# Block-sparse attention: order of the quads, who copies the chosen blocks, and how values and the output projection are formed

### Which function is being tuned?

```python
def _forward(x, W_Q, W_K, W_V, W_O):
    ...
    Q = heads(x @ W_Q)
    K = heads(x @ W_K)
    V = heads(x @ W_V)
    Qp = Q.reshape(Bx, H, Tr, BM, D).mean(axis=3)
    Kp = K.reshape(Bx, H, Tc, BN, D).mean(axis=3)
    avg_sc = jnp.einsum('bhid,bhjd->bhij', Qp, Kp).mean(axis=(0, 1))
    _, idx = jax.lax.top_k(avg_sc, k)
    ...
    Ksel = Kb[:, :, idx]
    Vsel = Vb[:, :, idx]
    ...
    logits = jnp.einsum('bhtqd,bhtknd->bhtqkn', Qb, Ksel).reshape(Bx, H, Tr, BM, k * BN) * scale
    P = jax.nn.softmax(logits, axis=-1)
    Ob = jnp.einsum('bhtqs,bhtsd->bhtqd', P, Vsel.reshape(Bx, H, Tr, k * BN, D))
    O = Ob.reshape(Bx, H, Nx, D).transpose(0, 2, 1, 3).reshape(Bx, Nx, Ex)
    return O @ W_O
...
x = x + _L1_attn_ref(_layernorm(x, axis=-1), L1_attn_W_Q, L1_attn_W_K, L1_attn_W_V, L1_attn_W_O)
```

### Which lines change?

Keys and values of all tokens are now projected first, and pieces of both are picked, where before the normalised input was picked and the values projected from it; a quad's values are now transposed (four transposes) where they were projected (four products). Quads alternate between the two sequences, so that quads 2f and 2f + 1 use query blocks 4f to 4f + 3. For those of f = 0 the three engines copy four pieces each; GpSimd alone copies the 36 others while the quads run, and it lays out all queries, two of which VectorE laid out before. Of the output, each head's slot is now picked by four VectorE operations on 128 columns (`kept`) before the division, and the output projection is one product where it was four. In the loop, values, output projection (now three quads behind, before two) and maxima come ahead of the transpose of the maxima, the sums and the weighing, and ScalarE takes the values ahead of the transposed maxima.

```diff
...
-        project_out = lambda n: [(("projected", n), "batch" if n % 4 == 3 else "vector")]
+        project_out = lambda n: [(("projected", n), "batch" if n >= self.QUADS - B else "vector")]
...
         for n in range(self.QUADS):
             yield from project("keys", n + 2)
+            yield from project("values", n + 2)
+            yield from project_out(n - 3) if n >= 3 else []
+            yield from maxima(n + 2) if n + 2 < self.QUADS else []
             yield from [(("turn", n + 1), "scalar")] if n + 1 < self.QUADS else []
             yield from [(("sums", n - 1), "vector"), (("out", n - 1), "vector")] if n else []
-            yield from project("values", n + 2)
-            yield from project_out(n - 2) if n >= 2 else []
-            yield from maxima(n + 2) if n + 2 < self.QUADS else []
...
-        yield from project_out(last - 1) + project_out(last)
+        yield from project_out(last - 2) + project_out(last - 1) + project_out(last)
...
     def cut(self, n):
-        return slice(n * P, (n + 1) * P)
-
-    def units(self, n):
-        return slice(4 * (n % 4), 4 * (n % 4) + 4)
+        at = n % 2 * S + n // 2 * P
+        return slice(at, at + P)
 
     def picked_keys(self, n, u):
-        return self.k_picked[:, n // 4, 4 * (n % 4) + u, :, :].rearrange("p s j -> p (s j)")
+        return self.k_picked[:, n % 2, n // 2 * 4 + u, :, :].rearrange("p s j -> p (s j)")
...
         def values(n):
+            if n % 2 == 0:
+                self.wait_picked(pe, n // 2)
             self.wait_free(pe, ("values", n))
             for u in range(4):
-                last = c.mm(self.ring(("values", n))[0:K, u * D:(u + 1) * D],
-                            self.h_picked[:, n // 4, 4 * (n % 4) + u, :, :].rearrange("p s j -> p (s j)"),
-                            c.par("l1a", "wv"))
+                last = c.nc.tensor.transpose(self.ring(("values", n))[0:K, u * D:(u + 1) * D],
+                                             self.v_turned[:, n % 2, n // 2 * 4 + u, :, :].rearrange("p s j -> p (s j)"),
+                                             c.const("ident"))
...
         def maxima(n):
-            if n < 2:
-                pe.wait_ge(self.blocks_by_vector, n + 1)
-            else:
-                pe.wait_ge(self.blocks_by_pool, n - 1)
+            pe.wait_ge(self.blocks_ready, n + 1)
...
         def project(n):
-            self.wait_taken(pe, ("out", n))
             self.wait_free(pe, ("projected", n))
-            rows = self.rows[:, n % 2, :].rearrange("p (u j q) -> p u j q", j=4, q=BLOCK)
-            for j in range(4):
-                last = c.mm(self.ring(("projected", n))[:, 0:P], self.wo_slots[:, j, :], rows[:, :, j, :],
-                            start=(j == 0), stop=(j == 3))
-            last.then_inc(self.ring_filled.semaphore, 1)
+            pe.wait_ge(*self.rows_ready.at(n + 1))
+            c.mm(self.ring(("projected", n))[:, 0:P], c.par("l1a", "wo"),
+                 self.rows[:, n % 2, :]).then_inc(self.ring_filled.semaphore, 1)
...
@@ -1083,19 +1075,20 @@
             shifted(n)
             if n + 2 < self.QUADS and "keys" in self.projects:
                 keys(n + 2)
+            if n + 2 < self.QUADS:
+                values(n + 2)
+            if n >= 3:
+                project(n - 3)
+            if n + 2 < self.QUADS:
+                maxima(n + 2)
             if n + 1 < self.QUADS:
                 turn_peaks(n + 1)
             if n:
                 sums(n - 1)
                 weigh(n - 1)
-            if n + 2 < self.QUADS:
-                values(n + 2)
-            if n >= 2:
-                project(n - 2)
-            if n + 2 < self.QUADS:
-                maxima(n + 2)
         sums(self.QUADS - 1)
         weigh(self.QUADS - 1)
+        project(self.QUADS - 3)
         project(self.QUADS - 2)
         project(self.QUADS - 1)
...
             exponentials(n)
             if n + 2 < self.QUADS:
                 take_keys(n + 2)
+            if n + 2 < self.QUADS:
+                take_values(n + 2)
             if n + 1 < self.QUADS:
                 take_turned(n + 1)
-            if n + 2 < self.QUADS:
-                take_values(n + 2)
...
             self.wait_filled(dve, ("out", n))
+            out = self.ring(("out", n))[:, :].rearrange("p (u j q) -> p j u q", j=4, q=BLOCK)
+            kept = [self.kept[:, j, :].rearrange("p (u q) -> p u q", u=4) for j in range(4)]
+            slots = c.const("slots")
+            c.dve_then(dve, v.tensor_scalar(kept[0], out[:, 0, :, :], slots[:, 0:1], None, ALU.mult))
+            for j in range(1, 3):
+                c.dve_then(dve, v.scalar_tensor_tensor(kept[j], out[:, j, :, :], slots[:, j:j + 1], kept[j - 1],
+                                                       ALU.mult, ALU.add))
+            v.scalar_tensor_tensor(kept[3], out[:, 3, :, :], slots[:, 3:4], kept[2], ALU.mult,
+                                   ALU.add).then_inc(taken, 1)
+            self.wait_taken(dve, ("out", n))
             if n >= 2:
                 self.wait_filled(dve, ("projected", n - 2))
-            shape = [P, 4, 4, BLOCK]
-            inverse = self.inverse[:, n % 2, :].rearrange("p (u q) -> p u q", u=4)
-            spread = lambda ap: ap.rearrange("p (u j q) -> p u j q", j=4, q=BLOCK)
-            v.tensor_tensor(spread(self.rows[:, n % 2, :]), spread(self.ring(("out", n))[:, :]),
-                            inverse.unsqueeze(2).broadcast_to(shape), ALU.mult).then_inc(taken, 1)
+            v.tensor_tensor(self.rows[:, n % 2, :], self.kept[:, 3, :], self.inverse[:, n % 2, :],
+                            ALU.mult).then_inc(self.rows_ready.semaphore, 1)
...
         maxima(1)
         for n in range(self.QUADS):
+            if n >= 3:
+                add_projected(n - 3)
+            if n + 2 < self.QUADS:
+                maxima(n + 2)
             if n:
                 normalise(n - 1)
-            if n >= 2:
-                add_projected(n - 2)
-            if n + 2 < self.QUADS:
-                maxima(n + 2)
         normalise(self.QUADS - 1)
+        add_projected(self.QUADS - 3)
         add_projected(self.QUADS - 2)
         add_projected(self.QUADS - 1)
...
+        self.vk, self.q = c.part(0, 2, N), c.part(2 * N, N)
+        self.of_tokens = c.part(0, 2 * B, S)
...
         for b in range(B):
-            c.mm(c.bank[6 + b][:, :], c.par("l1a", "wk"), self.h[:, b * S:(b + 1) * S]).then_inc(self.k_ready, 1)
+            c.mm(c.bank[6 + b][:, :], c.par("l1a", "wk"), self.h[:, b * S:(b + 1) * S]).then_inc(self.vk_ready, 1)
+        for b in range(B):
+            pe.wait_ge(*self.q_taken.at(b + 1))
+            c.mm(c.bank[4 + b][:, :], c.par("l1a", "wv"), self.h[:, b * S:(b + 1) * S]).then_inc(self.vk_ready, 1)
         pe.wait_ge(self.choice_step, 2)
         self.choose_product([(small[0:NBLK, 64:64 + NBLK], self.means[:, 0, b, :], self.means[:, 1, b, :],
                               b == 0, b == B - 1) for b in range(B)])
@@ -1265,28 +1267,36 @@
...
         pe.wait_ge(*self.q_taken.at(B))
-        pe.wait_ge(self.k_taken, B)
-        for semaphore in self.picked_by.values():
-            pe.wait_ge(semaphore, NBLK)
+        pe.wait_ge(self.vk_taken, 2 * B)
...
-    def copy_chosen(self, engine, copy, slot, done):
-
-        engine.wait_ge(self.choice_step, 4)
-        engine.wait_ge(self.k_taken, B)
-        for i in range(NBLK):
+    def wait_picked(self, pe, fourth):
+
+        if fourth == 0:
+            pe.wait_ge(self.picked_by["vector"], 4)
+            pe.wait_ge(self.picked_by["scalar"], 4)
+        pe.wait_ge(self.picked_by["pool"], 4 + 4 * TOPB * fourth)
+
+    def copy_chosen(self, engine, copy, fourth, slot, done):
+
+        if fourth == 0:
+            engine.wait_ge(self.choice_step, 4)
+            engine.wait_ge(self.vk_taken, 2 * B)
+        for i in range(4 * fourth, 4 * fourth + 4):
             at = i * TOPB + slot
             token = engine.value_load(self.token_words[0:1, at:at + 1], min_val=0, max_val=S - BLOCK)
-            copy(self.picked[:, :, i, slot, :], self.hk[:, :, bass.ds(token, BLOCK)]).then_inc(done, 1)
+            copy(self.picked[:, :, i, slot, :], self.of_tokens[:, :, bass.ds(token, BLOCK)]).then_inc(done, 1)
...
         self.take_queries(act)
-        for b in range(B):
-            act.wait_ge(self.k_ready, b + 1)
-            c.nc.scalar.copy(self.k[:, b * S:(b + 1) * S], c.bank[6 + b][:, :]).then_inc(self.k_taken, 1)
-        self.copy_chosen(act, c.nc.scalar.copy, 1, self.picked_by["scalar"])
+        for i in range(2 * B):
+            act.wait_ge(self.vk_ready, i + 1)
+            at = i % B * S
+            c.nc.scalar.copy(self.vk[:, 1 - i // B, at:at + S],
+                             c.bank[6 + i if i < B else 2 + i][:, :]).then_inc(self.vk_taken, 1)
+        self.copy_chosen(act, c.nc.scalar.copy, 0, 1, self.picked_by["scalar"])
...
         dve.wait_ge(self.choice_product, 3)
```

(77 more changed lines are left out.)

### What did one profiled run look like?

How to read it: one execution, slowest core, us unless ns; L and a number is a source line. 1 busy time by engine, 2 the same in 40 slices (tenths; PEclk the granted TensorE clock), 3 DMA queues, 4 the chain that set the end, 5 groups by cost and what they waited for, 6 DMA issues and landing times.

```text
span 1424.6 us, 18774 instructions
## 1 busy us (share of the span) xinstructions
PE 1295.8 (91%) x6888; PEld 715.8 (50%) x6908; DVE 736.2 (52%) x2022; ACT 505.9 (36%) x1126; POOL 240.9 (17%) x298
## 2 busy tenths in 40 slices
PE   7999999759999999999899799999998855989999
PEld 4764444347645444466466435445554633546443
DVE  5754333424546333766675545434774697335433
ACT  3453222233245122165165155234355221023233
POOL 0224000120103000000000103898233021000000
PEclk9999999969889999999999789999899857887999
DMA  7000110100000100100000000110300010000010
GB/s 273 1 1 23 45 45 0 48 1 3 2 1 0 47 32 0 45 2 2 0 2 1 0 1 1 44 30 1 119 1 1 2 35 18 0 0 1 29 45 15
DMA packets 8266, 32.65 MB, mean 23 GB/s; under 512 B 1296, under 2 KB 2416, under 8 KB 7536
## 3 DMA queue, kind: packets, MB, share of 16 engines
q1 hardware_dynamic: 8176, 31.46, 6.2%
HBM read 30.67 MB, written 0.52 MB: 22 GB/s over the span
## 4 chain that ended last, share of the span: by engine, by line
PE 83%; DVE 7%; issue 6%; ACT 2%; POOL 1%; DVEq 0%; DMA 0%; POOLq 0%; SPq 0%; ACTq 0%
PE bank L212 76%; PE bank L548 3%; DVE arena L1160 1%; PE bank L1704 1%; PE bank L575 1%; POOL arena L3060 1%; PE bank L731 0%; POOL probs L3064 0%; PE bank L1024 0%; DVE arena L1849 0%; DVEq L1279 0%; PE bank L2040 0%; DMA early_params<-in_params_l0a 0%; DVE arena L324 0%; ACT hidden L2158 0%
## 5 line engine op out<-in xcount | busy, mean ns | idle before, releaser
L2617 DVE TENSOR_TENSOR arena<-arena,bank 128x512 f32<-128x512 f32 (+1 forms) x240 | 160.6, 686 | 286.5 <-PE bank L212 168.0
L212 PE MATMUL bank<-arena 128*32 128x16 f32 (+14 forms) x1972 | 255.2, 422 | 50.6 <-ACT probs L3003 14.3
L212 PE MATMUL bank<-h,expert_weights 128*128 128x512 f32 (+1 forms) x536 | 264.5, 598 | 0.0
L212 PE MATMUL bank<-arena,expert_weights 128*128 128x512 f32 (+1 forms) x480 | 237.8, 593 | 0.8
L212 PEld LDWEIGHTS bank<-arena 32*128 32x128 f32 (+5 forms) x1972 | 147.2, 194 | 117.7 <-issue 30.6
L212 PEld LDWEIGHTS bank<-h,expert_weights 128*128 128x128 f32 (+1 forms) x536 | 101.0, 190 | 125.3 <-issue 122.3
L212 PEld LDWEIGHTS bank<-arena,expert_weights 128*128 128x128 f32 (+1 forms) x480 | 91.0, 190 | 109.3 <-issue 95.2
L2506 ACT ACTIVATE arena<-bank 128x512 f32<-128x512 f32 (+1 forms) x112 | 66.9, 597 | 198.1 <-PE bank L212 198.1
L212 PE MATMUL bank<-scaled_h,expert_weights 128*128 128x512 f32 x168 | 85.8, 592 | 0.0
L2506 ACT ACTIVATE arena<-bank,params_l3f 128x512 f32<-128x512 f32 x64 | 44.0, 687 | 71.0 <-PE bank L212 71.0
L2506 ACT ACTIVATE arena<-bank,params_l2f 128x512 f32<-128x512 f32 x64 | 43.5, 687 | 66.1 <-PE bank L212 66.0
(11 more groups left out here) (340 smaller groups left out, 1823.1 us busy)
## 6 DMA issues: line engine op xcount, KB each, us to landing
expert_weights<-in_l0f_experts SPq DMA_DIRECT2D x8, 768.0 KB, 4.3
expert_weights<-in_l1f_experts SPq DMA_DIRECT2D x8, 544.0 KB, 3.8
expert_weights<-in_l2f_experts SPq DMA_DIRECT2D x8, 512.0 KB, 3.5
early_params<-in_dft SPq DMA_DIRECT2D x2, 2048.0 KB, 10.6
expert_weights<-in_l3f_experts SPq DMA_DIRECT2D x8, 512.0 KB, 3.5
early_params<-in_params_l2a SPq DMA_DIRECT2D x1, 2061.5 KB, 11.1
params_l3x<-in_params_l3x SPq DMA_DIRECT2D x1, 1288.5 KB, 13.9
early_params<-in_params_l0x SPq DMA_DIRECT2D x1, 1024.5 KB, 7.8
```

The costliest lines, as they stand in the source:

```text
L212: return self.nc.tensor.matmul(out, lhsT, rhs, start=start, stop=stop, skip_group_check=True)
L2617: v.tensor_tensor(self.slot(k), self.slot(k), other, ALU.mult).then_inc(self.hidden_ready, 1)
```

### How long did it take before?

| what | value |
|---|---|
| median of 3 runs | 1423.19 us (1422.72 to 1436.85) |
| profiled execution: its time, its span | 1427.33 us, 1424.6 us |
| busy share PE, DVE, ACT, POOL | 91%, 52%, 36%, 17% |
| 281 to 294 us (copies): PE busy, granted clock | 0.04 of 13.00 us, 0.50 |
| 294 to 308 us (first quads): PE busy, granted clock | 10.44 of 14.00 us, 0.50 |
| 308 to 312 us: PE busy, granted clock | 3.91 of 4.00 us, 0.70 |
| 320 to 352 us (four quads): PE busy, granted clock | 28.77 of 32.00 us, 1.00 |
| 320 to 352 us: DVE, ACT, POOL busy | 15.45, 12.43, 0.00 us |

### What happened to the run time?

Slower: a run takes 0.88% more time than it did.

The changed kernel takes 1432.95 us (median of 20 runs, 1428.40 to 1446.75) against 1422.14 us before; the ratio is 1.0088 with a 95% interval of 1.0073 to 1.0103, so it is slower by about 0.9%. The profiled execution has a span of 1434.7 us, 10.1 more than before.

A forecast was written before the change was run, and what follows sets the result against it. TensorE was taken to wait for the 48 copies before the loop and to be nearly always busy in it. The terms 9 - 3 - 2.8 + 1.7 gave 5 us gained: 1418 us, range 1411 to 1425.

The forecast's parts named there:

- the four terms: Stage: 9 us gained ahead of the loop, 3 lost in two quads, 2.8 in four, 1.7 gained in the last two.
- A gain of 9 us until the first quad's shifted scores: Ahead of the loop: copies finish earlier and transposes are shorter than products, 9 us gained until the first shifted scores.
- A quad that takes 8.8 us instead of 8.1: In the loop: maxima wait 1.7 us behind ScalarE's exponentials, the transpose 0.8 us for VectorE; four quads lose 2.8 us.
- the half clock: In the loop: TensorE, idle a quarter of each quad, stays at half clock; about 1440 us, slower by over 1% 0.04.
- the two terms: In the loop: the first two quads lose 3 us, having fewer products to hide the wait; the next four lose 2.8 us.
- the 5.8 predicted: In the loop's first six quads: the loss from waits less savings, 3 us in two quads and 2.8 us in four.
- The last two quads: At the loop's end: without the wait of the maxima behind ScalarE, these quads gain 1.7 us.
- VectorE's five small operations hidden in the loop: In the loop on VectorE: five operations, estimated at 1.7 us in place of 0.69, stay hidden.
- GpSimd's 36 copies ahead of the quads that need them: In the loop: 12 copies, about 8 us, and two layings of 1.06 us per two quads keep ahead of 17 us.

### Why was the prediction wrong?

The prediction was 1418 us in a range of 1411 to 1425, a gain of 5 us; the kernel took 1432.95 us, a loss of 0.9% (ratio 1.0088, 1.0073 to 1.0103).

The main cause of the loss is the new loop order: ScalarE takes a quad's values out of PSUM only behind four exponentials, and the maxima, moved ahead of the weighing, wait for that copy. TensorE now waits twice in each quad, 2.0 us for ScalarE and 0.7 us until VectorE has reduced the maxima; and with these waits in the loop the granted clock falls below 1.00 in most quads, so that the products run slower as well. With the values transposed before the shifted scores and taken before the exponentials, and nothing else altered, the kernel took 1407.46 us, 25 us less; the maxima kept their new place there, so that place is not by itself the cause. The new order put alone into the old kernel took 1440.13 us, 18 us more than without it.

The prediction's sum was 9 - 3 - 2.8 + 1.7 us gained. Measured in the profiled executions, the four terms are 9.43 - 8.54 - 9.97 + 0.24, a loss of 8.8 us. Point by point:

- A gain of 9 us until the first quad's shifted scores, from fewer copies ahead of the loop: right. It was 9.43 us to the first exponentials, and 9.25 us to the shifted scores (30.55 us from the stage's start, before 39.80).
- A quad that takes 8.8 us instead of 8.1, by a wait of 1.7 us behind ScalarE and 0.8 us behind VectorE: the mechanism was right and the size nearly so. The one quad at full clock took 9.07 us, with waits of 2.01 and 0.70 us.
- **The step that failed is the clock.** The prediction summed the loop at the full clock, with 3 us lost in the first two quads and 2.8 us in the next four, and kept the half clock apart as an unlikely case that would hold for the whole loop and end at about 1440 us (slower by over 1% had a chance of 0.04); a clock between the two levels had no term. Measured are 8.54 us and 9.97 us, with the clock at 0.67 to 0.84 in five of these six stretches. When TensorE was given idle products to do in the wait, which frees nothing, the clock was 1.00 from the second stretch on, the two terms were 3.58 us and 4.40 us, and the kernel took 1423.31 us, 10 us less. So of 18.5 us lost in the six stretches, about 10.5 are the clock, and about 8.0 remain, which are the waits less what the shorter products save; the 5.8 predicted is for the same. The 8.0 hold a little clock too, as the first stretch still had 0.86.
- The last two quads, forecast to gain 1.7 us because they lack the wait behind ScalarE: 0.24 us. The stretch without the wait gained 1.17 us, but the end lost 0.93 us, as the last output projection waited 2.28 us for VectorE's five operations.
- VectorE's five small operations hidden in the loop, and GpSimd's 36 copies ahead of the quads that need them: right. The five took 1.73 us (0.35, twice 0.37, 0.35 and 0.29), predicted 1.7. The last of those copies ended at 314.3 us of the span, and TensorE first read from its group at 347.8 us.

Two cuts of 7 to 8 us in the changed loop had the clock at 0.91 and 0.98 while TensorE was 65% and 69% busy; behind the second it was 0.50 and 0.53, while TensorE was 90% and 100% busy. The views are busy times by stretches of the changed kernel (PE, PEld, DVE, ACT, POOL, then granted clock, DMA share, GB/s):

```profile
325.00:333.00 8.00, 5.18 (x104) 3.69 (x100) 3.48 (x9) 3.11 (x6) 0.00 (x0) 0.91 0.00 0
345.00:352.00 7.00, 4.80 (x110) 3.47 (x98) 3.02 (x8) 2.53 (x5) 0.00 (x0) 0.98 0.00 0
352.00:357.00 5.00, 4.50 (x68) 3.69 (x68) 2.71 (x5) 0.58 (x1) 0.00 (x0) 0.50 0.01 3
357.00:359.00 2.00, 2.00 (x40) 1.91 (x40) 1.55 (x5) 0.00 (x0) 0.00 (x0) 0.53 0.00 0
```

In the quad of these cuts the low clock came behind the waits and fell on the weighing and the shifted scores, which have no wait in them. Weighing and sums took 3.64 us at half clock, 1.95 us at full. By the Trainium skill, "TensorE: Matmul & The Clock Gate", A second HAM failure mode: psum-queue depth-cycling, in a kernel whose products cycle through PSUM banks, frequent small idle times between groups of products made the clock swing between its two levels. The trace agrees: no single wait in this loop was longer than 2.12 us, and the clock swung between 1.2 and 2.4 GHz (0.50 and 0.98 in the cuts above).

### What carries over to other kernels?

When a reordering puts waits into a loop that had kept TensorE about 90% busy at full clock, price them twice: the waits themselves, and the products of the loop at a clock that averages between the two levels; here the second part was about 10.5 of the 18.5 us lost. Before moving a product ahead, look at which engine empties its bank and what stands before that in the engine's own queue: moving one ScalarE copy ahead of four exponentials, with the transposes that feed it, was worth 25 us. A run in which idle products fill the wait tells the two parts apart: here it left the dependency as it was and still took 10 us off.

### What did the hardware show that was not expected?

More work made the kernel faster: six idle products of 128 columns in each of six quads (1.50 us a quad) took it from 1432.95 to 1423.31 us. The granted clock averaged 0.74 from 301 to 360 us in the changed loop, with waits of 2.0 and 0.7 us a quad; with the values first and waits of at most 0.47 and 0.84 us it was 1.00 throughout. With the old order put back, with a wait of 1.57 us a quad, it averaged 1.00 in some quads and 0.82 in others. With the new order alone in the old kernel it averaged 0.62 to 0.67 in the first three stretches and 1.00 in the four behind them, in the same order of work. What in the pattern of the waits decides on the clock was not tried, only that work in their place keeps it up.
